# Routing intermediates moved into PSUM, and the two variance sums moved to GpSimd, in a cross-attention and mixture-of-experts kernel

### Which function is being tuned?

```python
x = x + attention(layernorm(x), ctx)             # softmax over 512 keys
h = (x - mean) / sqrt(var + 1e-5) * gamma + beta
probs = softmax(h @ router_w.T)                  # 8 logits for each token
top_prob, top_idx = max(probs), argmax(probs)
shared = silu(h @ sw1.T) @ sw2.T
routed = top_prob * (silu(h @ ew1[top_idx].T) @ ew2[top_idx].T)
x = x + shared + routed
```

### What was edited?

The copy of the logits to SBUF is left out, and the functions `take_logits` (step 37) and `choose` (step 38) become one `choose` at step 37. It reads the logits in `TBK`, writes the score into other columns of the same bank, and takes comparison and index product in one instruction for each block of tokens. `destinations` keeps its intermediates in the bank as well. TensorE's next writer of the bank waits for `hot_ready`, where it waited for `logits_ready`. The sums of variance and epsilon of both layer norms go from VectorE to GpSimd, ahead of the power that reads them.

```diff
@@ -61,9 +61,8 @@
 H_LO_AT = 32
 TURN_H_AT = 33
 ROUTE_AT = 36
-LOGITS_AT = 37
 EXP_AT = 38
-HOT_AT = 38
+HOT_AT = 37
 ESUM_AT = 40
 UP_AT = (38, 40)
 US_AT = (39, 41)
...
@@ -185,16 +184,12 @@
         gate = [sb(f"gate{i}", [P, 2, T], F32) for i in range(2)]
         g_hl = sb("g_hl", [P, 2, FC, T], F16)
 
-        logits = sb("logits", [P, TB, E], F32)
         top = sb("top", [P, TB], F32)
-        score = sb("score", [P, TB, E], F32)
         best = sb("best", [P, TB], F32)
         hot16 = sb("hot16", [P, TB, E], F16)
         exps = sb("exps", [P, TB, E], F32)
         esum = sb("esum", [P, TB], F32)
         base = sb("base", [P, 2, E], F32)
-        place = sb("place", [P, TB, E], F32)
-        dest_f = sb("dest_f", [P, TB], F32)
         dest = [sb(f"dest{i}", [P, TB], U32) for i in range(2)]
 
         total = sb("total", [P, E], F32)
...
@@ -251,7 +246,7 @@
         stats2, var2, ve2_ready, rs2_ready = sem("stats2"), sem("var2"), sem("ve2_ready"), sem("rs2_ready")
         hc_ready, h_ready, h_hi_ready, h_lo_ready = sem("hc_ready"), sem("h_ready"), sem("h_hi_ready"), sem("h_lo_ready")
         h_turned = sem("h_turned")
-        route_full, logits_ready, exps_in, exps_ready = sem("route_full"), sem("logits_ready"), sem("exps_in"), sem("exps_ready")
+        route_full, exps_in, exps_ready = sem("route_full"), sem("exps_in"), sem("exps_ready")
         prob_ready, hot_ready, rank_full = sem("prob_ready"), sem("hot_ready"), sem("rank_full")
         dest_ready, id_ready = sem("dest_ready"), sem("id_ready")
         up_full, us_ready, th_ready, gate_ready = sem("up_full"), sem("us_ready"), sem("th_ready"), sem("gate_ready")
...
@@ -477,6 +472,8 @@
             g.memset(rec[1][:, :, :], 0.0).then_inc(const_ready, 1)
 
             def pow_x(b):
+                pool.wait_ge(var1, b * 2 + 2)
+                g.tensor_scalar(ve1[:, :], mv1[:, :, 1], EPS, 1.0, ALU.add, ALU.mult).then_inc(ve1_ready, 1)
                 pool.wait_ge(ve1_ready, b + 1)
                 g.tensor_tensor(rs1[:, :], ve1[:, :], minus_half[:, :], ALU.pow).then_inc(rs1_ready, 1)
                 pool.wait_ge(rs1_ready, b + 1)
...
@@ -484,6 +481,8 @@
                     g.tensor_scalar(sh1[:, i:i + 1], mv1[:, i, 0:1], -1.0, rs1[:, i:i + 1], ALU.mult, ALU.mult).then_inc(sh1_ready, 1)
 
             def pow_2(b):
+                pool.wait_ge(var2, b * 2 + 2)
+                g.tensor_scalar(ve2[:, :], mv2[:, :, 1], EPS * EPS / (1.0 + EPS), 1.0, ALU.add, ALU.mult).then_inc(ve2_ready, 1)
                 pool.wait_ge(ve2_ready, b + 1)
                 g.tensor_tensor(rs2[:, :], ve2[:, :], minus_half[:, :], ALU.pow).then_inc(rs2_ready, 1)
                 pool.wait_ge(rs2_ready, b + 1)
...
@@ -747,6 +746,9 @@
                 ins.then_inc(dve_step, 1)
                 dve.wait_ge(dve_step, step[0])
 
+            def bank_te(k):
+                return TBK[:, k * TB * E:(k + 1) * TB * E].rearrange("p (t e) -> p t e", e=E)
+
             def settle(s, value):
                 dve.wait_ge(s, value)
                 v.memset(pause[:, :], 0.0)
...
@@ -780,8 +782,6 @@
                 settle(stats1, b * 2 + 2)
                 for i in range(TB):
                     v.bn_aggr(mv1[:, i, :], st1[:, i, :]).then_inc(var1, 1)
-                dve.wait_ge(var1, b * 2 + 2)
-                v.scalar_tensor_tensor(ve1[:, :], mv1[:, :, 1], EPS, mv1[:, :, 1], ALU.add, ALU.max).then_inc(ve1_ready, 1)
 
             def front_lo(b, j):
                 n = FRONT_RANK[b, j]
...
@@ -829,25 +829,20 @@
                     settle(stats2, b * 2 + 2)
                     for k in range(TB):
                         v.bn_aggr(mv2[:, k, :], st2[:, k, :]).then_inc(var2, 1)
-                    dve.wait_ge(var2, b * 2 + 2)
-                    v.scalar_tensor_tensor(ve2[:, :], mv2[:, :, 1], EPS * EPS / (1.0 + EPS), mv2[:, :, 1], ALU.add, ALU.max).then_inc(ve2_ready, 1)
-
-            def take_logits(b):
+
+            def choose(b):
+
                 TE = [P, TB, E]
                 dve.wait_ge(route_full, b + 1)
-                v.tensor_copy(logits[:, :, :], TBK[:, 0:TB * E].rearrange("p (t e) -> p t e", e=E)).then_inc(logits_ready, 1)
-                dve.wait_ge(logits_ready, b + 1)
-                then(v.tensor_reduce(top[:, :], logits[:, :, :], AX.X, ALU.max))
-                for i in range(TB):
-                    v.scalar_tensor_tensor(exps[:, i, :], logits[:, i, :], top[:, i:i + 1], least[:, :], ALU.subtract, ALU.min)\
-                        .then_inc(exps_in, 1)
-                then(v.tensor_tensor(score[:, :, :], logits[:, :, :], spread(top[:, :], TE, 2), ALU.is_equal))
-
-            def choose(b):
-                TE = [P, TB, E]
-                then(v.tensor_tensor(score[:, :, :], score[:, :, :], spread(iota_down[:, :], TE, 1), ALU.mult))
-                then(v.tensor_reduce(best[:, :], score[:, :, :], AX.X, ALU.max))
-                v.tensor_tensor(hot16[:, :, :], score[:, :, :], spread(best[:, :], TE, 2), ALU.is_equal).then_inc(hot_ready, 1)
+                then(v.tensor_reduce(top[:, :], bank_te(0), AX.X, ALU.max))
+                for i in range(TB):
+                    v.tensor_scalar(exps[:, i, :], bank_te(0)[:, i, :], top[:, i:i + 1], None, ALU.subtract).then_inc(exps_in, 1)
+                for i in range(TB):
+                    last = v.scalar_tensor_tensor(bank_te(1)[:, i, :], bank_te(0)[:, i, :], top[:, i:i + 1], iota_down[:, :],
+                                                  ALU.is_equal, ALU.mult)
+                then(last)
+                then(v.tensor_reduce(best[:, :], bank_te(1), AX.X, ALU.max))
+                v.tensor_tensor(hot16[:, :, :], bank_te(1), spread(best[:, :], TE, 2), ALU.is_equal).then_inc(hot_ready, 1)
 
             def gate_prob(b):
                 dve.wait_ge(exps_ready, b + 1)
...
@@ -864,13 +859,11 @@
                 dve.wait_ge(rank_full, b + 1)
                 if b == 0:
                     then(v.tensor_copy(base[:, 0, :], iota_base[:, :]))
-                v.tensor_tensor(place[:, :, :], TBK[:, 0:TB * E].rearrange("p (t e) -> p t e", e=E), spread(base[:, b % 2, :], TE, 1),
-                                ALU.add)
+                v.tensor_tensor(bank_te(2), bank_te(0), spread(base[:, b % 2, :], TE, 1), ALU.add)
                 then(v.tensor_tensor(base[:, (b + 1) % 2, :], TBK[:, TB * E:TB * E + E], base[:, b % 2, :], ALU.add))
-                then(v.scalar_tensor_tensor(flat(place[:, :, :], "p t e -> p (t e)"), flat(place[:, :, :], "p t e -> p (t e)"), 1.0,
-                                            flat(hot16[:, :, :], "p t e -> p (t e)"), ALU.mult, ALU.mult))
-                then(v.tensor_reduce(dest_f[:, :], place[:, :, :], AX.X, ALU.add))
-                v.scalar_tensor_tensor(dest[b % 2][:, :], dest_f[:, :], 1.0, dest_f[:, :], ALU.mult, ALU.max).then_inc(dest_ready, 1)
+                then(v.tensor_tensor(bank_te(2), bank_te(2), hot16[:, :, :], ALU.mult))
+                then(v.tensor_reduce(TBK[:, 4 * TB * E:4 * TB * E + TB], bank_te(2), AX.X, ALU.add))
+                v.tensor_copy(dest[b % 2][:, :], TBK[:, 4 * TB * E:4 * TB * E + TB]).then_inc(dest_ready, 1)
 
             def up_scaled(b, j):
                 dve.wait_ge(up_full, b * 2 + j + 1)
...
@@ -982,8 +975,8 @@
                 for j in range(2):
                     if (b := due(s, US_AT[j])) is not None:
                         up_scaled(b, j)
-                if (b := due(s, LOGITS_AT)) is not None:
-                    take_logits(b)
+                if (b := due(s, HOT_AT)) is not None:
+                    choose(b)
                 if (b := due(s, DEST_AT)) is not None:
                     destinations(b)
                 if (b := due(s, RES_AT)) is not None:
...
@@ -1000,8 +993,6 @@
                 for i in range(TB):
                     if (b := due(s, STATS_2_AT[i])) is not None:
                         stats_2(b, i)
-                if (b := due(s, HOT_AT)) is not None:
-                    choose(b)
                 if (b := due(s, ESUM_AT)) is not None:
                     gate_prob(b)
                 if (n := raw_due(s, ABS_AT)) is not None:
...
@@ -1170,7 +1161,7 @@
                                             for c in range(IC)], start=False).then_inc(wo_full, 1)
 
             def route(b):
-                take_bank((logits_ready, b + 1))
+                take_bank((hot_ready, b + 1))
                 pe.wait_ge(h_turned, 32 * (b + 1))
                 if b == 0:
                     pe.wait_ge(router_ready, 1)
```

### What does the profiler show before the change?

One profiled execution on the slowest core, in us unless ns is written; L12 is line 12 of the kernel. 1 busy time (PEld: TensorE's weight loads), 2 busy tenths in 40 slices (PEclk: granted clock), 3 DMA queues, 4 the chain that ended last, 5 costly groups with the idle time before them and its releaser, 6 DMA issues.

```text
span 869.3 us, 22036 instructions
## 1 busy us (share of the span) xinstructions
PE 689.0 (79%) x7664; PEld 478.6 (55%) x7664; DVE 692.3 (80%) x1334; ACT 575.4 (66%) x1252; POOL 573.2 (66%) x590
## 2 busy tenths in 40 slices
PE   0688879888989898979888888879897655388874
PEld 0445646555756566656656565656565433266552
DVE  2677978798989899898989898989897732478774
ACT  1488787777878787878787777677876612144442
POOL 2056676969688888879696969596979844133333
PEclk9999998998999898999998989898998765599998
DMA  7179979898998989897979997979898741366652
GB/s 241 43 196 189 185 137 179 141 188 150 178 169 152 182 153 184 152 184 144 185 141 190 145 184 145 178 136 195 149 164 151 140 86 37 77 142 148 148 146 45
DMA packets 390772, 132.08 MB, mean 152 GB/s; under 512 B 364665, under 2 KB 382982, under 8 KB 390664
## 3 DMA queue, kind: packets, MB, share of 16 engines
q1 hardware_dynamic: 386232, 117.96, 74.1%
q0 software_dynamic: 4432, 12.72, 4.7%
HBM read 26.26 MB, written 15.76 MB: 48 GB/s over the span
## 4 chain that ended last, share of the span: by engine, by line
POOL 27%; DVE 20%; PE 17%; issue 10%; DMA 10%; SPq 10%; ACT 5%; DVEq 0%; ACTq 0%; POOLq 0%
POOL p_hl L505 13%; DMA pt<-p_hl 7%; PE FB L308 7%; SPq L446 5%; DVE neg_max L806 4%; POOL g_hl L519 3%; PE S L1145 2%; POOL h L501 2%; POOL h L499 2%; PE O L308 2%; DVE gate L884 2%; SPq L448 2%; SPq L444 2%; POOL o_hl L510 2%; DVE tern L935 2%
## 5 line engine op out<-in xcount | busy, mean ns | idle before, releaser
L505 POOL TENSOR_TENSOR p_hl<-probs,p_hl 128x512 f16<-128x512 f32 x256 | 306.8, 1204 | 129.6 <-ACT p_hl L661 127.6
L654 ACT ACTIVATE probs<-S,neg_max 128x512 f32<-128x512 f32 x256 | 174.4, 681 | 45.9 <-POOL p_hl L505 23.3
L308 PE MATMUL O<-v_hl,pt 128*128 128x64 f16 x3072 | 134.1, 197 | 57.5 <-DMA pt<-p_hl 47.7
L661 ACT ACTIVATE p_hl<-probs 128x512 f16<-128x512 f32 x256 | 159.8, 624 | 21.7 <-DMA pt<-p_hl 21.5
L806 DVE TENSOR_REDUCE neg_max<-S 128x2 f32<-128x1024 f32 x128 | 155.6, 1216 | 20.6 <-PE S L1145 20.2
L308 PEld LDWEIGHTS O<-v_hl,pt 128*128 128x128 f16 x3072 | 123.1, 101 | 83.8 <-DMA pt<-p_hl 36.6
L308 PE MATMUL FB<-xt,w_hl 128*128 128x256 f16 x768 | 116.2, 303 | 18.5 <-DVE v_hl L802 6.2
L1145 PE MATMUL S<-k_hl,q_hl 64*128 64x512 f16 x768 | 113.0, 403 | 2.1 <-DVE v_hl L802 2.0
L308 PEld LDWEIGHTS FB<-xt,w_hl 128*128 128x128 f16 x768 | 75.4, 108 | 53.2 <-issue 15.4
L575 POOL DMA_INDIRECT out<-x_in,slot_idx x39 | 37.9, 971 | 79.1 <-DVE x_in L1047 77.7
L727 ACT ACTIVATE gate<-probs 128x512 f32<-128x512 f32 x39 | 24.6, 631 | 70.3 <-DVE probs L1024 70.3
(11 more groups left out here) (176 smaller groups left out, 1555.4 us busy)
## 6 DMA issues: line engine op xcount, KB each, us to landing
w_raw<-in_L_ffn_expert_w SPq DMA_DIRECT2D x16, 512.0 KB, 4.6
k_hl<-rows SPq DMA_DIRECT2D x39, 132.0 KB, 2.3
x_in<-in_x SPq DMA_DIRECT2D x16, 256.0 KB, 3.0
c_in<-in_ctx SPq DMA_DIRECT2D x16, 256.0 KB, 3.4
pt<-p_hl SPq DMA_TRANSPOSE x256, 3.6
rows<-rec SPq DMA_DIRECT2D x1, 2080.0 KB, 10.9
w_raw<-in_L_ffn_shared_w SPq DMA_DIRECT2D x2, 512.0 KB, 6.4
k_hl<-rows SPq DMA_TRANSPOSE x39, 3.0
```

What stands on the lines that cost most here:

```text
L308: last = nc.tensor.matmul(o, l, r, start=(start and n == 0), stop=(n == len(terms_) - 1))
L505: g.tensor_tensor(p_hl[u % 4][:, 1, :], probs[u % 3][:, :], p_hl[u % 4][:, 0, :], ALU.subtract)\
L654: a_(probs[u % 3][:, :], S2[u // 2 % 2][:, u % 2, :], ACT.Exp, bias=neg_max[:, u // 2 % 4, u % 2:u % 2 + 1], accum_out=sums[:, u % 32:u % ...
L661: a_(p_hl[u % 4][:, 0, :], probs[u % 3][:, :], ACT.Copy).then_inc(p_hi_ready, 1)
```

### How long did it take before?

| what | value |
|---|---|
| median of the runs | 868.78 us (867.46 to 872.02) |
| profiled execution | 870.99 us, span 869.3 us |
| TensorE busy | 689.0 us (79%) |
| VectorE busy | 692.3 us (80%) |
| ScalarE, GpSimd busy | 575.4 us, 573.2 us (66% each) |
| VectorE, score times index (L848) | 9.7 us, mean 606 ns, x16 |
| VectorE, chosen expert (L850) | 7.9 us, mean 491 ns, x16 |
| VectorE, second variance sum (L833) | 5.7 us, mean 356 ns, x16 |
| VectorE, comparison of logits with the top (L844) | 2.6 us, mean 164 ns, x16 |

### What was expected?

VectorE was taken as fullest, DMA close behind at 0.92, limiting a batch's shrinking to about 8%. A bit over a third of 75 us, less part of 9, saves some 20 us: 848 us, range 830 to 866.

### Did it help?

Change in run time: +2.0%.

The changed kernel takes 886.31 us against 870.4 us for the kernel before on the same chip: slower, ratio 1.0196 (1.0144 to 1.0247). The time lies outside the range, and on the other side than forecast.

What follows compares the result with a forecast made beforehand.

Steps and rivals of the forecast that it cites:

- What VectorE loses: Small routing operations and variance sums on VectorE: each at about 165 ns with a PSUM operand, 75 us less, 4.7 a batch.
- the likely cause of the long ones: VectorE's small all-SBUF operations, such as exponent inputs at 1139 ns, are held up now and then, presumably by GpSimd's SBUF work.
- What of it lies on the path: Not all 75 us counts: exponent inputs stand where a batch's chain runs through VectorE; later it runs through GpSimd.
- a bit over a third of the 75 us: The part of VectorE's saving counted on to shorten the kernel; less part of GpSimd's 9 us, some 20 us.
- the fullest engine: Middle of the run: VectorE busy 224.40 of 250 us, TensorE 218.16, DMA close behind at 0.92.
- What GpSimd pays: Later stretch of each batch: two more small operations on GpSimd at about 270 ns each, 9 us in all.
- The rival that was named: Strongest way to end slower: bank wait, GpSimd's 9 us and removed waits off the path, about 880 us; slower 0.07.
- TensorE's longer wait for the bank: TensorE's next use of the bank waits for the whole choice, some ten operations at 165 ns, instead of one copy.
- GpSimd's new work: In the 880 us case, GpSimd gets its 9 us on the stretch where the chain runs through it.
- the removed waits being off the path: In the 880 us case, the waits taken off VectorE do not lie on the path; no separate size given.

### Why was the prediction wrong?

**The main cause.** The change moved two sums per batch from VectorE, which had time to spare where it counts, to GpSimd, which has none there. With both sums back on VectorE and all the rest of the change kept, the kernel took 868.4 us, ratio 0.9982 (0.9949 to 1.0015); with the sums moved and nothing else changed, it took 878.84 us, ratio 1.0126. GpSimd makes the low halves of the probabilities that a DMA transposes for TensorE. From the sum of the second layer norm on, it works for 24 us of a batch (400.47 to 424.09) with no break longer than 0.17 us. The changed kernel's timeline, from the low half ahead of that sum:

```profile
399.22 1.16 POOL L504 TENSOR_TENSOR p_hl<-probs,p_hl 128x512 f16<-128x512 f32 x1
400.47 0.19 POOL L485 TENSOR_SCALAR ve<-mv 128x2 f32<-128x2 f32 x1
400.74 0.72 POOL L487 TENSOR_TENSOR rs<-ve,minus_half 128x2 f32<-128x2 f32 x1
401.57 0.50 POOL L490 TENSOR_SCALAR sh<-mv,rs 128x1 f32<-128x1 f32 x2
402.03 1.15 POOL L504 TENSOR_TENSOR p_hl<-probs,p_hl 128x512 f16<-128x512 f32 x1
403.15 1.15 POOL L518 TENSOR_TENSOR g_hl<-gate,g_hl 128x512 f16<-128x512 f32 x1
```

The power starts at 400.74, which is 0.36 us after the end of the low half (399.22 + 1.16 = 400.38): the sum's 0.19 us, the wait for its end, and a start that no longer overlaps with the low half. In the kernel before, with the sum on VectorE, the power follows the low halves at once:

```profile
405.40 2.27 POOL L505 TENSOR_TENSOR p_hl<-probs,p_hl 128x512 f16<-128x512 f32 x2
407.63 0.70 POOL L481 TENSOR_TENSOR rs<-ve,minus_half 128x2 f32<-128x2 f32 x1
```

29 of the 32 sums stand behind a low half like this. On the average of these the power starts 0.03 us before the low half's end with the routing in PSUM and the sums on VectorE, and 0.37 us after it in the changed kernel: 0.40 us a sum, 11.6 us in all. With two more operations of the sum's size ahead of each sum, 64 in all, which put off what follows by 0.25 us each, the kernel took 898.18 us, 11.9 us more.

**What VectorE loses: right.** The prediction took 75 us off VectorE by having each small operation at some 165 ns; they took 159 to 225 ns, and the trace after has 70.9 us less. It called GpSimd's work the likely cause of the long ones, and the traces bear that out: with all operands in SBUF, a pair of exponent inputs took 3.14 us in the loop (from 416.43 on) while GpSimd issued a scatter and made two low halves, and 0.36 us in the drain, the stretch behind the last batch's attention, when GpSimd had nothing to do. The kernel before:

```profile
416.10 1.00 POOL L541 DMA_INDIRECT rows<-rec,dest  x1 [0.17 <-issue]
417.11 2.29 POOL L505 TENSOR_TENSOR p_hl<-probs,p_hl 128x512 f16<-128x512 f32 x2
...
727.47 0.36 DVE L842 SCALAR_TENSOR_TENSOR exps<-logits,top,least 128x8 f32<-128x8 f32 x2
```

Out of PSUM the pair took 0.36 us in the loop too. The Trainium skill, SBUF — State Buffer, section "SBUF: two separate sides", says that VectorE and GpSimd share a pair of ports that one of them holds for a whole instruction while the other is blocked, and counts among the holders VectorE's instructions with two SBUF inputs, against a GpSimd instruction that reads SBUF. The long waits agree with it: the maximum of 3014 ns fell to 227 once an input stood in PSUM. The instruction's form changed as well, but the new score, of the old form and with one input in PSUM, took at most 226 ns in all 32.

**What of it lies on the path: wrong, and this is the step that failed.** The prediction counted on a bit over a third of the 75 us, because in the chain of waits the exponent inputs stood in a stretch that ran through VectorE. With the routing in PSUM and the sums left on VectorE, VectorE was 55.8 us less busy and the kernel no faster (868.4 us, ratio 0.9982): nothing that can be measured came of a gain that was forecast at over 25 us. That it went into waits is shown: VectorE waited 46 us more in the loop for TensorE and ScalarE. Why they were no sooner is a reading of the rows: while VectorE was held up, GpSimd and the DMA were making the transposed probabilities that TensorE waits for, and taking the hold-up away hardly makes these come sooner. (The prediction also called VectorE the fullest engine; by its own row the DMA engines were as full, 0.92 against 224.40 / 250 = 0.90.) VectorE's maxima and its next wait show it, before:

```profile
414.08 1.21 DVE L806 TENSOR_REDUCE neg_max<-S 128x2 f32<-128x1024 f32 x1
...
423.79 1.21 DVE L806 TENSOR_REDUCE neg_max<-S 128x2 f32<-128x1024 f32 x1
424.92 0.68 DVE L879 TENSOR_TENSOR us<-TBK,up_scale 128x512 f32<-128x512 f32 x1
...
427.51 1.21 DVE L806 TENSOR_REDUCE neg_max<-S 128x2 f32<-128x1024 f32 x1
```

and after:

```profile
418.75 1.21 DVE L806 TENSOR_REDUCE neg_max<-S 128x2 f32<-128x1024 f32 x1
...
426.06 1.22 DVE L806 TENSOR_REDUCE neg_max<-S 128x2 f32<-128x1024 f32 x1 [1.61 <-PE S L1136]
430.02 0.69 DVE L872 TENSOR_TENSOR us<-TBK,up_scale 128x512 f32<-128x512 f32 x1 [2.73 <-PE TBK L1183]
...
432.79 1.23 DVE L806 TENSOR_REDUCE neg_max<-S 128x2 f32<-128x1024 f32 x1
```

The first gap shrinks from 9.7 to 7.3 us, as the removed hold-up would have it; the next grows from 3.7 to 6.7, because VectorE now waits for TensorE. With the routing in PSUM and the sums on VectorE the same gaps are 8.3 and 6.7 us (maxima at 409.50, 417.81 and 424.50), with the same two waits:

```profile
417.81 1.23 DVE L804 TENSOR_REDUCE neg_max<-S 128x2 f32<-128x1024 f32 x1 [2.68 <-PE S L1136]
421.63 0.69 DVE L872 TENSOR_TENSOR us<-TBK,up_scale 128x512 f32<-128x512 f32 x1 [2.59 <-PE TBK L1183]
```

TensorE itself waits for transposed probabilities at that point, before:

```profile
416.69 0.51 PE L308 MATMUL O<-v_hl,pt 128*128 128x64 f16 x12 [1.81 <-DMA pt<-p_hl]
418.22 0.54 PE L308 MATMUL O<-v_hl,pt 128*128 128x64 f16 x12 [1.03 <-DMA pt<-p_hl]
```

and after:

```profile
421.62 0.51 PE L303 MATMUL O<-v_hl,pt 128*128 128x64 f16 x12 [2.07 <-DMA pt<-p_hl]
423.80 0.82 PE L303 MATMUL O<-v_hl,pt 128*128 128x64 f16 x12 [1.68 <-DMA pt<-p_hl]
424.56 1.46 PE L1136 MATMUL S<-k_hl,q_hl 64*128 64x512 f16 x6
```

In the changed kernel's chain, the second of these waits goes back to a DMA transposition that landed after 5.1 us, where the median is 3.7, and from there to the low half at 417.03. How much of TensorE's wait is GpSimd's and how much the DMA's was not taken apart here.

**What GpSimd pays: the mechanism right, the price too small.** The prediction had two operations of 270 ns a batch, 9 us, and took only part of it as on the path. The rows above have 0.40 us a sum, 11.6 us in all. Moved alone, the sums cost 8.3 us by the medians and 11 by the ratio. With the routing in PSUM, an unneeded operation of the same size on GpSimd, with the sums on VectorE, cost 14 us by the ratios, and the move itself 17.9 us by the medians. So GpSimd's longer list accounts for most of the loss; the rest, some 6 us, stays open. TensorE's clock doesn't size it: its 7664 matmuls were busy for 692.1 us in the changed kernel and 683.3 with the sums back, at a granted clock of 0.899 and 0.913 of full speed on the mean of the run. But in the kernel before they were busy for 689.0 us at 0.912, and that kernel took no longer than the one with the sums back. A later power also reaches TensorE by another way than the low halves: ScalarE, which makes the exponentials, waits for the norm's shift behind the power for 36.1 us in the changed kernel and 24.3 with the sums back. No run parts the two ways.

**The rival that was named: two of its three parts.** It had 880 us from TensorE's longer wait for the bank, from GpSimd's new work, and from the removed waits being off the path. The last two are what the runs show. The first is small: with the single choice as the only change, the kernel took 870.98 us, ratio 1.0002 (0.9969 to 1.0036). It shows where nothing else is left to do, in the drain of the last batch; with the sums back on VectorE, TensorE's timeline there reads

```profile
719.96 0.46 PE L303 MATMUL TBK<-rw_hl,ht 128*128 128x8 f16 x12 [5.08 <-DMA ht<-rec]
721.77 0.39 PE L1182 MATMUL TBK<-ht,up 128*128 128x256 f16 x1 [1.35 <-DVE hot L845]
```

where the kernel before waited 0.27 us for the logits:

```profile
727.28 0.40 PE L1191 MATMUL TBK<-ht,up 128*128 128x256 f16 x1 [0.27 <-DVE logits L838]
```

That is about 1 us, once. In the same profile the loop's last maximum starts 7.5 us earlier than before (679.6 against 687.1), and 5.4 us earlier with the choice alone. This is about as much as GpSimd's own work became shorter (573.2 to 566.4 us with the sums on VectorE), which would fit a loop that GpSimd sets; single profiles don't show it. The span with the sums on VectorE is only 3.4 us shorter, as the drain to the first product of an expert tile took 1.6 us longer and the expert tiles 2.5 us longer. The tiles' code is unchanged, and their stage varied between 117 and 122 us in the eight profiles without regard to the edits.

### What carries over to other kernels?

Time in which one engine is held up by another is not always time that the kernel gets back: ask what the engine that holds it was doing, and whether that work was due next anyway. Before a small operation moves from a full engine to another, look at that engine's timeline in the same stretch, not at its share of the span: GpSimd was busy for 66% of the span, VectorE for 80%, and yet GpSimd was the one with nothing to spare where it counted. The price there is not the operation's own length, 0.19 us, but how much later the next step starts, 0.40 us, times the number of such operations.

### What did the runs show of the hardware?

An operation of 128x2 elements takes 0.19 us on GpSimd; the next one starts 0.25 us after it where it waits for nothing, and 0.27 us where it waits for its end. The power of the same two columns takes 0.70 to 0.72 us. A power whose input was ready started 0.04 us before the recorded end of the low half ahead of it (407.63 against 407.67); with the 0.19 us sum in between it started 0.36 us after that end, so that the sum took 0.40 us of GpSimd's time. When VectorE stopped waiting, GpSimd got a little faster too: its 256 low halves took 306.8 us before, 298.9 us with only the routing in PSUM, 296.9 us in the changed kernel. The exponent inputs, a pair of which took up to 3.14 us beside GpSimd's work, took 0.36 us a pair when one input stood in PSUM, and also from SBUF when GpSimd was idle.
